# Three fp32r products for the query, key and value projection of a windowed-attention network, its weights split while the stage before ends, and another order of calls

## The chip, the cores and the metric

The kernel runs on one core of one Trainium2 chip. A core has five engines with queues of their own, which meet only at semaphores: TensorE (PE in the profile; its weight loads are PEld), VectorE (DVE), ScalarE (ACT), GpSimd (POOL) and SyncE (SP), whose queue issues the transfers. The metric is device time in microseconds (us): the median of the runs that are shown.

## The reference, cut to what matters

The input is x of shape (2, 1024, 128). Two sublayers follow each other, each with a residual sum and a layer norm on either side. The first is causal attention with 16 heads of 64, to which a small graph network on the same attention matrix is added. The second, which the change is about, has DEPTH = 2 layers of this form:

```
_layer(x):
    h = shift_token(x)                  # the upper 64 features come from the token before
    q, k, v = split(h @ wqkv)           # 128 -> 3 * 512
    q, k = l2norm(q)*qs, l2norm(k)*ks   # per head of 64, 8 heads
    q, k = rotary_xpos(q, k)
    o = local_attention(q, k, v)        # windows of 64, look back one window
    x = x + o @ wo
    h = layernorm(shift_token(x))*g + b
    a, g = split(h @ w1 + b1)           # 128 -> 2 * 341
    x = x + (a * gelu(g)) @ w2 + b2
x = x + layernorm(L0_attn(layernorm(x)));  x = x + layernorm(L0_ffn(layernorm(x)))
```

## The kernel before

**First part.** 32 heads (16 heads for each of 2 sequences) pass through a loop `for t in range(NH + 2)`, written out on each engine. All large products there are made of fp32r products: an operand is split into a part that fp32r holds and the rest (hi and lo), and hi*hi, hi*lo and lo*hi are summed in PSUM. In the last two turns, t = 32 and 33, no head starts any more; what is left of heads 30 and 31 runs out, and the second part's first block starts beside it.

**Second part.** The tokens form 16 blocks of 128, and with two layers there are 32 blocks a = 0..31. Four of them are a group g, for which the feed-forward part runs at once. The loop `for k in range(NA + 1)` (NA = 32) works as a pipeline: in turn k, block k has its scores, softmax and transposed weights, block k+1 is transposed (qkT), block k+2 is projected, squared and rotated, and block k-1 gets its attention output and projection. On PE a turn is: `scores2(k)` (lines 941 and 944), `qkv(k+2)` (801, 802, 807), `qkT(k+1)` (927), `av2(k-1)` (974), `eT(k)` (955), `proj2(k-1)` (989). On ACT: `exps` (1321, eight activations), `square` (1226), copies out of PSUM (`qkT` 1309, `outT` 1339, `values2` 1300, `eT` 1331). On DVE: `softmax` (1938 and 1942, the row maximum of each half), `norms` (1926), `normalise` (1951 and 1953, for each half), `squares` (1787), `rotate` (1801, 1803, 1807), `add` (1964). On POOL: `squares` (1514).

The feed-forward calls of a group are spread over the turns by a small table:

```
def due(k, o):
    q, r = divmod(k - 6, 4)
    q -= o // 4
    return [q] if k < NA and r == o % 4 and 0 <= q < NG else []
```

So k = 6, 10, 14, ... has the token shift and layer norm of a group (`shift`, `norm`: 1579 to 1592, with a POOL power at 1412) and the `down` product of the group before (1987); k = 7, 11, ... has `hT` and two gates; k = 8, 12, ... has the third gate (1015), `gelu` (1362 and 1363) and `up(g, 0)`; k = 9, 13, ... has `up(g, 1)` and `up(g, 2)` (DVE 1979). The text calls these four kinds of turn the norm turn, the gate turn, the gelu turn and the up turn. In k = 0 to 5, where no group is due, the layer norms that lead from the first sublayer to the second are done for the second sequence (`onward_stats` and `onward_rest`). `xT(g)` transposes a group's X and copies it shifted by a token into a buffer HT (1220 and 1221).

What sets the order: each engine executes its calls in the order in which they are written, and waits at the head of its queue for the semaphores that a call names. All feed-forward products share one PSUM bank, FB; `fb_before` gives for each use of it the step before, which must have read the bank out. The projection is three fp32 matmuls of 512 columns, each of which the profile shows as two instructions.

## Time and profile before

| | |
|---|---|
| median of 3 runs | 1457.83 us (1454.03 to 1460.81) |
| profiled execution | 1456.49 us, of which span 1454.4 us |
| first part, about | 0 to 1005 us |
| second part, about | 1005 to 1454 us |
| busy over the span: PE, DVE, ACT, POOL | 93%, 84%, 69%, 28% |
| granted TensorE clock, mean | 0.981 of full speed |

Times in the profile count from the start of the span. A matmul's end is modelled and reaches into the next one's start, so the pace of PE is read from start to start. "Idle before, releaser" is how long an engine stood still in front of an instruction, and whose semaphore came last. A share of busy time is a mean over stages with different limits, so the rows further down are taken from single turns of the loop.

### The profile page before, as it was taken

What the parts mean: (1) busy time and instruction counts of PE and PEld (TensorE: products, weight loads), DVE (VectorE), ACT (ScalarE), POOL (GpSimd) and SP (SyncE); (2) the same over time, 40 slices, a digit from 0 to 9 for tenths busy, and PEclk for the clock granted to TensorE, in tenths of its full rate; (3) what the DMA queues carried; (4) which work ended last, traced back from release to release, by engine and by line L of the source; (5) the groups of instructions that cost most, each with busy time, mean ns of one, the idle gap of its engine ahead of it and who ended that gap; (6) DMA issues with size and microseconds to landing.
All of it is one profiled execution on the core that took longest, in us unless ns stands there. A gap on an engine that the chain in (4) does not pass through costs nothing. (4 is left out here: it accounts for less than half of the span.)

```text
span 1454.4 us, 27979 instructions
## 1 busy us (share of the span) xinstructions
PE 1352.3 (93%) x9344; PEld 1062.2 (73%) x9344; DVE 1222.5 (84%) x3713; ACT 1002.5 (69%) x2376; POOL 405.8 (28%) x482
## 2 busy tenths in 40 slices
PE   6999999999999999999999999998888999999886
PEld 4678887888888888888788788875555666665663
DVE  6588998899889988999899988976888887887875
ACT  3467776777777777777777777764567778778573
POOL 1022333221321232334324343233223422222211
PEclk9899999999999999999999999999789999999999
DMA  5021111211121121111211123202200101101000
GB/s 141 4 48 38 39 34 42 43 30 34 41 45 30 30 47 42 30 30 40 50 31 30 34 45 72 53 23 65 49 16 20 23 20 23 23 19 23 23 12 22
DMA packets 40666, 53.24 MB, mean 37 GB/s; under 512 B 11679, under 2 KB 23883, under 8 KB 40523
## 3 DMA queue, kind: packets, MB, share of 16 engines
q1 hardware_dynamic: 40522, 51.46, 15.4%
q8 instruction: 74, 1.21, 0.4%
q14 instruction: 70, 0.57, 0.1%
HBM read 9.89 MB, written 1.05 MB: 8 GB/s over the span
## 5 line engine op out<-in xcount | busy, mean ns | idle before, releaser
L1164 ACT ACTIVATE t<-PS 128x512 f32<-128x512 f32 (+3 forms) x384 | 190.1, 495 | 67.8 <-DVE PS L1675 33.1
L1688 DVE TENSOR_TENSOR t<-t 128x512 fp32r<-128x512 f32 (+3 forms) x384 | 211.8, 555 | 7.0 <-ACT t L1165 7.0
L1165 ACT ACTIVATE t<-PS 128x512 fp32r<-128x512 f32 (+3 forms) x384 | 190.2, 495 | 0.0
L1321 ACT ACTIVATE t<-PS,t 128x128 f32<-128x128 f32 x256 | 113.3, 463 | 68.8 <-DVE t L1942 68.8
L745 PE MATMUL PS<-t 128*128 128x512 f32 (+3 forms) x384 | 138.3, 360 | 23.3 <-ACT t L1198 21.6
L1514 POOL TENSOR_TENSOR t<-t 128x16 f32<-128x16 f32 x32 | 92.9, 2902 | 230.8 <-DVE t L1789 230.8
L1478 POOL TENSOR_TENSOR t<-t 128x256 f32<-128x256 f32 x64 | 39.3, 614 | 411.9 <-DVE t L1708 391.0
L664 PE MATMUL PS<-t 128*128 128x512 f32 (+3 forms) x384 | 137.9, 373 | 2.3 <-DVE t L1663 0.9
L694 PE MATMUL PS<-t 128*128 128x512 f32 (+3 forms) x384 | 138.1, 360 | 1.4 <-ACT t L1165 1.1
L1660 DVE CUSTOM_DVE_ANT_0 PS<-PS,t 128x256 f32<-128x256 f32 (+3 forms) x256 | 125.5, 491 | 16.3 <-PE PS L664 15.6
L695 PE MATMUL PS<-t 65*128 65x512 f32 (+3 forms) x384 | 134.6, 351 | 0.0
L710 PE MATMUL PS<-t 128*66 128x512 f32 (+3 forms) x384 | 131.3, 342 | 0.0
L711 PE MATMUL PS<-t 128*66 128x512 f32 (+3 forms) x384 | 130.0, 339 | 0.0
L746 PE MATMUL PS<-t 128*128 128x512 f32 (+3 forms) x384 | 129.5, 346 | 0.0
L712 PE MATMUL PS<-t 128*66 128x512 f32 (+3 forms) x384 | 128.7, 339 | 0.0
L1412 POOL TENSOR_TENSOR t<-t 128x4 f32<-128x4 f32 (+1 forms) x36 | 31.7, 881 | 258.2 <-DVE t L1586 258.2
L745 PEld LDWEIGHTS PS<-t 128*128 128x128 f32 x384 | 72.3, 188 | 41.8 <-ACT t L1198 26.1
L1675 DVE TENSOR_TENSOR PS<-PS,t 128x128 f32<-128x128 f32 x256 | 73.9, 297 | 26.3 <-PE PS L695 24.4
L694 PEld LDWEIGHTS PS<-t 128*128 128x128 f32 x384 | 73.2, 191 | 26.7 <-ACT t L1165 11.9
L1663 DVE TENSOR_REDUCE t<-PS 128x1 f32<-128x512 f32 x128 | 87.2, 682 | 5.7 <-PE PS L664 5.7
L664 PEld LDWEIGHTS PS<-t 128*128 128x128 f32 x384 | 71.5, 192 | 19.2 <-DMA t<-t 7.1
L1685 DVE SCALAR_TENSOR_TENSOR t<-t 128x128 f32<-128x128 f32 x256 | 75.0, 293 | 11.8 <-ACT t L1164 11.8
(211 smaller groups left out, 3728.4 us busy)
## 6 DMA issues: line engine op xcount, KB each, us to landing
t<-t SPq DMA_DIRECT2D x184, 128.0 KB, 2.2
t<-t SPq DMA_DIRECT2D x62, 256.0 KB, 3.4
t<-in_c_rot SPq DMA_DIRECT2D x4, 512.0 KB, 5.8
t<-in_L_ffn_wqkv SPq DMA_DIRECT2D x2, 768.0 KB, 6.1
t<-in_L_attn_Wv SPq DMA_DIRECT2D x2, 512.0 KB, 7.3
out<-t SPq DMA_DIRECT2D x4, 256.0 KB, 2.3
t<-in_L_ffn_w SPq DMA_DIRECT2D x2, 341.0 KB
t<-in_L_attn_x SPq DMA_DIRECT2D x2, 256.0 KB, 3.2
```

The costliest lines, as they stand in the source:

```text
L664: e.matmul(bank(b)[:, 0:hi - lo], Q1[r][:, ib * P:(ib + 1) * P], K1[r][:, lo:hi], start=True, stop=True).then_inc(p_max.up((t, k)), 1)
L694: e.matmul(b[:, 0:n], K1[r][:, jb * P:(jb + 1) * P], Q1[r][:, i0:i0 + n], start=True, stop=False)
L695: e.matmul(b[:, 0:n], K2[r][:, jb * P:(jb + 1) * P], Q2[r][:, i0:i0 + n], start=False, stop=True).then_inc(p_sc.up((t, k)), 1)
L710: e.matmul(dst, VH[r][:, jb, :], Eh[:, o:o + n], start=(jb == 0), stop=False)
L711: e.matmul(dst, VL[r][:, jb, :], Eh[:, o:o + n], start=False, stop=False)
L712: m = e.matmul(dst, VH[r][:, jb, :], El[:, o:o + n], start=False, stop=(jb == 4 * c + 3))
L745: e.matmul(dst, F2[:, jb, :], Eh[:, o:o + n], start=(jb == 0), stop=False)
L746: e.matmul(dst, F2[:, jb, :], El[:, o:o + n], start=False, stop=False).then_inc(p_hop.up((t, k)), 1)
L1164: e.activation(Es[:, k % NS, 0:n], b[:, 0:n], ACT.Exp).then_inc(a_es.up((t, k)), 1)
L1165: e.activation(Eh[:, o:o + n], b[:, 0:n], ACT.Exp).then_inc(a_eh.up((t, k)), 1)
L1660: e.tensor_tensor_reduce(s, s, cmx[:, 4 * P - (hi - lo):4 * P], -1.0, FAR, ALU.add, ALU.min, accum_out=n[:, c, ib:ib + 1]).then_inc(d_max. ...
L1688: e.tensor_tensor(El[:, o:o + n], Es[:, k % NS, 0:n], f32(Eh[:, o:o + n]), ALU.subtract).then_inc(d_el.up((t, k)), 1)
```

## The change

The projection of the second part takes the form of the products of the first. The group's shifted X is split into `HTh` and `HTl`: ACT copies the transposed group into `HTh` (the conversion to fp32r) and DVE subtracts it from PSUM into `HTl` (`low`). The weights are split into `Wh` and `Wl`: ACT converts (`apart_hi`), POOL subtracts (`split`), a third of 512 columns at a time, for layer 0 in turn t = 31 of the head loop and for layer 1 in turn k = 13. Each fp32 matmul becomes three fp32r matmuls (`product`). Both layers' weights use one buffer, V keeps 4 blocks instead of 8, and buffers change places; two memsets go. The second half of the diff writes the calls of the second part in another order on PE, ACT, DVE and POOL.

```diff
-                tok = HT[b][:, kb * P:(kb + 1) * P]
-                e.matmul(bank(QB), tok, wqkv[l][:, 0:512], start=True, stop=True)
-                e.matmul(bank(KB), tok, wqkv[l][:, 512:1024], start=True, stop=True).then_inc(p_qk.up(a), 1)
+                def product(b, i):
+                    cols = slice(512 * i, 512 * i + 512)
+                    q.wait_ge(*w_w[l, i])
+                    e.matmul(bank(b), hi, Wh[:, cols], start=True, stop=False)
+                    e.matmul(bank(b), hi, Wl[:, cols], start=False, stop=False)
+                    return e.matmul(bank(b), lo, Wh[:, cols], start=False, stop=True)
+                product(QB, 0)
+                product(KB, 1).then_inc(p_qk.up(a), 1)
...
-                e.matmul(bank(VB), tok, wqkv[l][:, 1024:1536], start=True, stop=True).then_inc(p_v.up(a), 1)
+                product(VB, 2).then_inc(p_v.up(a), 1)
...
+            def apart_hi(l):          # ACT
+                q.wait_ge(ld[f"wqkv{l}"], 16)
+                if l:
+                    q.wait_ge(*p_v[15])
+                for i in range(3):
+                    cols = slice(512 * i, 512 * i + 512)
+                    e.copy(Wh[:, cols], wqkv[:, cols]).then_inc(a_w.up((l, i)), 1)
...
+            def split(l):             # POOL
+                if l == 0:
+                    q.wait_ge(*p_sc[NH - 2, NTL - 1])
+                for i in range(3):
+                    cols = slice(512 * i, 512 * i + 512)
+                    q.wait_ge(*a_w[l, i])
+                    e.tensor_tensor(Wl[:, cols], wqkv[:, cols], f32(Wh[:, cols]), ALU.subtract).then_inc(w_w.up((l, i)), 1)
...
+            def low(g, bk=FB):        # DVE
+                hi, lo = HTh[g % 2], HTl[g % 2]
+                q.wait_ge(*a_xT[g])
...
+                    for T in (HTh, HTl):
+                        e.tensor_copy(T[1][64:P, 0:1], f32(T[0][64:P, 512:513]))
...
+                e.tensor_tensor(lo[0:64, 0:512], bank(bk)[0:64, :], f32(hi[0:64, 0:512]), ALU.subtract)
+                e.tensor_tensor(lo[64:P, 1:513], bank(bk)[64:P, :], f32(hi[64:P, 1:513]), ALU.subtract).then_inc(d_xl.up(g), 1)
...
@@ ACT, the loop of the second part
                 exps(k)
                 for g in due(k, 2):
                     gate(g, 2)
+                if k + 2 < NA:
+                    square(k + 2)
+                if k == 13:
+                    apart_hi(1)
                 for g in due(k, 1):
                     hT(g)
+                qkT(k + 1, 0)
                 if k + 2 < NA:
-                    square(k + 2)
-                for g in due(k, 2):
-                    gelu(g)
-                qkT(k + 1, 0)
+                    values2(k + 2)
                 outT(k - 1)
                 for g in due(k, 1):
                     gate(g, 1)
-                if k + 2 < NA:
-                    values2(k + 2)
                 eT(k)
-                qkT(k + 1, 1)
                 for g in due(k, 4):
                     if g + 4 < NG:
                         xT(g + 4)
+                qkT(k + 1, 1)
                 for g in due(k, 1):
                     gate(g, 0)
+                for g in due(k, 2):
+                    gelu(g)
@@ DVE, the loop of the second part
+                softmax(k)
                 if k < 6:
                     onward_stats(8 + 4 * (k // 3), k % 3, 4)
-                softmax(k)
+                for g in due(k, 3):
+                    up(g, 1)
+                if k in (3, 6):
+                    low(1 + k // 3)
                 norms(k + 1)
                 for g in due(k, 0):
                     norm(g)
                 normalise(k)
                 for g in due(k, 4):
                     down(g)
+                if k < 6:
+                    onward_rest(8 + 4 * (k // 3), k % 3, 4)
                 if k + 2 < NA:
                     squares(k + 2)
-                for g in due(k, 3):
-                    up(g, 1)
                 if k + 2 < NA:
                     rotate(k + 2)
+                add(k - 1)
+                for g in due(k, 4):
+                    if g + 4 < NG:
+                        low(g + 4)
+                for g in due(k, 3):
+                    up(g, 2)
                 for g in due(k, 2):
                     up(g, 0)
-                for g in due(k, 3):
-                    up(g, 2)
...
-                if k < 6:
-                    onward_rest(8 + 4 * (k // 3), k % 3, 4)
-                add(k - 1)
```

On PE, `gate(g, 2)` and `qkT(k+1, 0)` move ahead of `qkv(k+2)`, `gate(g, 1)` behind `eT(k)`, `up(g, 2)` ahead of `qkT(k+1, 1)` and `xT(g+4)` ahead of `proj2(k-1)`. On POOL, `shift(g)` and the norm's power come first in a turn, `part` (the rotary tables of layer 1, turns 8 to 11) behind them. In turn t = 32 DVE has `low(0)` and `low(1)` ahead of `graph2b(31)`.

How the instructions stand on DVE in turn k = 1, from the end of one rotation (1807 before, 1865 after) to the next softmax. Before, the statistics (BN_STATS) and the rest of the layer norm:

```order
L1579 BN_STATS t<-t 128x6 x4
L1583 BN_AGGR t<-t 128x2 x4
L1586 TENSOR_SCALAR t<-t 128x4
L1938 TENSOR_REDUCE t<-PS 128x4
L1942 TENSOR_TENSOR t<-t 128x4
L1938 TENSOR_REDUCE t<-PS 128x4
L1942 TENSOR_TENSOR t<-t 128x4
L1926 TENSOR_TENSOR t<-t 128x512
L1927 TENSOR_SCALAR t<-t 128x4x2
L1951 RECIPROCAL t<-t 128x4
L1953 TENSOR_TENSOR t<-t 128x512
```

and after, with the softmax's maximum at 1996, `norms` at 1984 and `normalise` at 2009:

```order
L1996 TENSOR_REDUCE t<-PS 128x4
L2000 TENSOR_TENSOR t<-t 128x4
L1996 TENSOR_REDUCE t<-PS 128x4
L2000 TENSOR_TENSOR t<-t 128x4
L1621 BN_STATS t<-t 128x6 x4
L1625 BN_AGGR t<-t 128x2 x4
L1628 TENSOR_SCALAR t<-t 128x4
L1984 TENSOR_TENSOR t<-t 128x512
L1985 TENSOR_SCALAR t<-t 128x4x2
L2009 RECIPROCAL t<-t 128x4
L2011 TENSOR_TENSOR t<-t 128x512
```

The statistics have moved from ahead of the softmax to behind it.

On ACT in the gelu turn k = 12, from the third gate (1357) to the next turn's exponentials. Before:

```order
L1357 ACTIVATE t<-PS,t 85x512
L1226 ACTIVATE t<-PS 128x1024
L1362 ACT_TABLE_LOAD
L1362 ACTIVATE t<-t 128x1024
L1363 ACTIVATE t<-t 85x512
L1309 COPY t<-PS 128x512
L1339 COPY t<-PS 128x512
L1300 COPY t<-PS 128x512
L1331 COPY t<-PS 128x512 x2
L1309 COPY t<-PS 128x4x128
L1321 ACT_TABLE_LOAD
```

and after, with the gate at 1385, the square at 1252 and the gelu at 1390 and 1391:

```order
L1385 ACTIVATE t<-PS,t 85x512
L1252 ACTIVATE t<-PS 128x1024
L1337 COPY t<-PS 128x512
L1328 COPY t<-PS 128x512
L1367 COPY t<-PS 128x512
L1359 COPY t<-PS 128x512 x2
L1337 COPY t<-PS 128x4x128
L1390 ACT_TABLE_LOAD
L1390 ACTIVATE t<-t 128x1024
L1391 ACTIVATE t<-t 85x512
L1349 ACT_TABLE_LOAD
```

The gelu has moved behind the five copies, the last of which (1337, qkT of the next block) is what the next scores wait for.

On DVE in the up turn k = 17, from its softmax to `squares`. Before, where the instruction 1979 is `up`:

```order
L1942 TENSOR_TENSOR t<-t 128x4
L1926 TENSOR_TENSOR t<-t 128x512
L1927 TENSOR_SCALAR t<-t 128x4x2
L1951 RECIPROCAL t<-t 128x4
L1953 TENSOR_TENSOR t<-t 128x512
L1951 RECIPROCAL t<-t 128x4
L1953 TENSOR_TENSOR t<-t 128x512
L1787 TENSOR_REDUCE t<-t 128x16
L1789 TENSOR_SCALAR t<-t 128x16
L1979 SCALAR_TENSOR_TENSOR t<-PS,t 128x512
```

and after, where `up` is 2037:

```order
L2000 TENSOR_TENSOR t<-t 128x4
L2037 SCALAR_TENSOR_TENSOR t<-PS,t 128x512
L1984 TENSOR_TENSOR t<-t 128x512
L1985 TENSOR_SCALAR t<-t 128x4x2
L2009 RECIPROCAL t<-t 128x4
L2011 TENSOR_TENSOR t<-t 128x512
L2009 RECIPROCAL t<-t 128x4
L2011 TENSOR_TENSOR t<-t 128x512
L1845 TENSOR_REDUCE t<-t 128x16
L1847 TENSOR_SCALAR t<-t 128x16
```

`up(g, 1)` has moved from behind `squares` to right behind the softmax.

## Rows read from the trace of the kernel before

**Rows 1.** Windows: us, then busy (instructions) of each engine, clock, DMA share, GB/s.
```profile
1034.00:1048.00 14.00, 13.96 (x72) 9.40 (x74) 12.38 (x32) 7.61 (x24) 3.91 (x2) 0.55 0.09 20
1089.00:1140.00 51.00, 45.18 (x425) 30.46 (x422) 40.95 (x87) 38.10 (x105) 16.94 (x8) 1.00 0.09 19
1206.00:1256.00 50.00, 47.21 (x432) 32.63 (x431) 41.26 (x86) 37.90 (x104) 12.96 (x6) 1.00 0.10 22
```

**Rows 2.** Timeline of DVE: start, length; first reduction of each softmax, turns 16 to 20.
```profile
1221.60 0.69 DVE L1938 TENSOR_REDUCE t<-PS 128x4 f32<-128x512 f32 x1
...
1234.92 0.69 DVE L1938 TENSOR_REDUCE t<-PS 128x4 f32<-128x512 f32 x1 [1.40 <-PE PS L944]
...
1247.03 0.68 DVE L1938 TENSOR_REDUCE t<-PS 128x4 f32<-128x512 f32 x1
...
1260.28 0.68 DVE L1938 TENSOR_REDUCE t<-PS 128x4 f32<-128x512 f32 x1
...
1271.80 0.69 DVE L1938 TENSOR_REDUCE t<-PS 128x4 f32<-128x512 f32 x1
```

**Rows 3.** Timeline of PE, turn 17: scores, projection in fp32, qkT, up, av2.
```profile
1233.46 0.39 PE L941 MATMUL PS<-t 128*128 128x512 bf16 x1 [0.30 <-ACT t L1309]
...
1236.14 1.12 PE L801 MATMUL PS<-t 128*128 128x512 f32 x2
...
1238.82 0.60 PE L927 MATMUL PS<-t 128*128 128x128 f32 x4
...
1239.26 1.02 PE L1021 MATMUL PS<-t 128*128 128x512 f32 x2
...
1240.21 1.15 PE L974 MATMUL PS<-t 128*64 128x64 f32 x32
```

**Rows 4.** Timeline of PE, first part: from one fp32r product to the fourth.
```profile
609.25 0.40 PE L710 MATMUL PS<-t 128*66 128x512 f32 x1
...
609.94 0.40 PE L694 MATMUL PS<-t 128*128 128x512 f32 x1
```

**Rows 5.** Waits between 1008 and 1090 us: total us, times, longest.
```profile
DVE t L1951 <- ACT t L1321: 7.8, 12, 0.9
```

**Rows 6.** Timeline of DVE, turn 2: statistics, then the first reduction of the softmax.
```profile
1040.78 0.87 DVE L1579 BATCH_NORM_STATS2 t<-t 128x6 f32<-128x128 f32 x4
...
1042.17 0.69 DVE L1938 TENSOR_REDUCE t<-PS 128x4 f32<-128x512 f32 x1
```

**Rows 7.** Timeline of DVE: a sum of 512 columns with one operand in PSUM.
```profile
1254.57 0.68 DVE L1987 TENSOR_TENSOR t<-t,PS 128x512 f32<-128x512 f32 x1
```

**Rows 8.** Timeline of ACT, turns 16 and 17: gelu, a copy, exponentials, square.
```profile
1227.64 1.28 ACT L1362 ACT_TABLE_LOAD   x1
...
1230.42 0.56 ACT L1309 COPY t<-PS 128x512 f32<-128x512 f32 x1
...
1233.42 1.28 ACT L1321 ACT_TABLE_LOAD   x1
...
1235.84 0.46 ACT L1321 ACTIVATE t<-PS,t 128x128 f32<-128x128 f32 x1 [1.14 <-DVE t L1942]
...
1239.34 1.04 ACT L1226 ACTIVATE t<-PS 128x1024 f32<-128x1024 f32 x1
```

**Rows 9.** Timeline of DVE: rotations; from one to the next are turns 10 and 14.
```profile
1140.97 1.22 DVE L1801 TENSOR_TENSOR t<-PS,t 128x1024 f32<-128x1024 f32 x1
...
1155.94 1.22 DVE L1801 TENSOR_TENSOR t<-PS,t 128x1024 f32<-128x1024 f32 x1
...
1192.21 1.21 DVE L1801 TENSOR_TENSOR t<-PS,t 128x1024 f32<-128x1024 f32 x1
...
1206.29 1.22 DVE L1801 TENSOR_TENSOR t<-PS,t 128x1024 f32<-128x1024 f32 x1
```

**Rows 10.** Timeline of POOL: a table's part in turn 9.
```profile
1143.34 1.26 POOL L1507 TENSOR_TENSOR t<-t 128x512 f32<-128x512 f32 x1
```

**Rows 11.** Timeline of DVE: the idle stretch of turn t = 32.
```profile
995.03 0.69 DVE L1749 TENSOR_TENSOR t<-PS,t 128x512 f32<-128x512 f32 x1 [3.43 <-PE PS L759]
```

More of the change, by code:

```diff
@@ L201, in program @@
             tabl.append((tile(4 * 512) if l else area_qk).rearrange("p (f k s d) -> p f k s d", f=2, k=8, s=2))
-        HT = [HT0, tile(NT + 2)]
+        H = tile(512).rearrange("p (k d) -> p k d", k=4)
+        sc8 = [tile(8) for _ in range(3)]
+        HT1, sq = tile(NT + 2), tile(1024)
+        HTh, HTl = [[T[:, 513 * i:513 * i + 513].bitcast(F32R) for i in range(2)] for T in (HT0, HT1)]
         KT = [tile(4 * (NT + DH)).rearrange("p (c n) -> p c n", c=4) for _ in range(NB)]
         QT = [tile(512).rearrange("p (c n) -> p c n", c=4) for _ in range(2)]
-        V = tile(8 * 512).rearrange("p (k n) -> p k n", k=8)
+        V = tile(4 * 512).rearrange("p (k n) -> p k n", k=4)
         VS = tile(8 * 512).rearrange("p (k n) -> p k n", k=8)
@@ L208, in program @@
         ss = [tile(16) for _ in range(3)]
-        sc8 = [tile(8) for _ in range(3)]
         nmx = [tile(8) for _ in range(2)]
@@ L347, in program @@
         a_xT = signal("a_xT", groups)
+        d_xl = signal("d_xl", groups)
+        thirds = [(l, i) for l in range(DEPTH) for i in range(3)]
+        a_w = signal("a_w", thirds)
+        w_w = signal("w_w", thirds)
         a_sq = signal("a_sq", blocks)
@@ L970, in av2 @@
                 for c in range(4):
-                    for w, v in enumerate((VS, V)):
+                    for w, v in enumerate((VS[:, kb, :], V[:, a % 4, :])):
                         for j in range(2):
@@ L1038, in tensor @@
                 scores2(k)
+                for g in due(k, 2):
+                    gate(g, 2)
                 if k in (3, 6):
@@ L1042, in tensor @@
                     shift(g)
-                for g in due(k, 2):
-                    gate(g, 2)
+                qkT(k + 1, 0)
+                for g in due(k, 4):
+                    down(g)
+                for g in due(k, 1):
+                    hT(g)
                 if k + 2 < NA:
                     qkv(k + 2)
-                for g in due(k, 1):
-                    hT(g)
-                for g in due(k, 4):
-                    down(g)
-                qkT(k + 1, 0)
                 for g in due(k, 3):
@@ L1054, in tensor @@
                 av2(k - 1)
-                for g in due(k, 1):
-                    gate(g, 1)
                 for g in due(k, 2):
@@ L1059, in tensor @@
                 eT(k)
-                qkT(k + 1, 1)
+                for g in due(k, 1):
+                    gate(g, 1)
                 for g in due(k, 3):
                     up(g, 2)
-                proj2(k - 1)
+                qkT(k + 1, 1)
                 for g in due(k, 4):
@@ L1066, in tensor @@
                         xT(g + 4)
+                proj2(k - 1)
                 for g in due(k, 1):
@@ L1296, in values2 @@
                 q.wait_ge(*p_v[a])
[L1297 to L1300 removed]
+                q.wait_ge(*p_o[a - 4])
+                if a >= 4:
+                    q.wait_ge(*vs_ready(a - 4))
+                e.copy(V[:, a % 4, :], bank(VB)).then_inc(a_vv.up(a), 1)
             def qkT(a, i):
@@ L1377, in scalar @@
                     gate(g, 2)
+                if k + 2 < NA:
+                    square(k + 2)
+                if k == 13:
+                    apart_hi(1)
                 for g in due(k, 1):
                     hT(g)
+                qkT(k + 1, 0)
                 if k + 2 < NA:
-                    square(k + 2)
-                for g in due(k, 2):
-                    gelu(g)
-                qkT(k + 1, 0)
+                    values2(k + 2)
                 outT(k - 1)
@@ L1394, in scalar @@
                         xT(g + 4)
+                qkT(k + 1, 1)
                 for g in due(k, 1):
                     gate(g, 0)
+                for g in due(k, 2):
+                    gelu(g)
             shift(7, 6)
@@ L1527, in gpsimd @@
                     part(0, t - NH + 2, 1)
+                if t == NH - 1:
+                    split(0)
                 if 2 <= t < 6:
@@ L1552, in gpsimd @@
             for k in range(NA + 1):
-                if k < 6:
-                    k0 = 8 + 4 * (k // 3)
-                    power(("mid", k % 3, k0), k0, k0 + 4)
-                if 8 <= k < 12:
-                    part(1, (k - 8) // 2, (k - 8) % 2)
+                if k == 13:
+                    split(1)
                 for g in due(k, 0):
@@ L1561, in gpsimd @@
                     power(("h", g), 0, 4)
+                if 8 <= k < 12:
+                    part(1, (k - 8) // 2, (k - 8) % 2)
+                if k < 6:
+                    k0 = 8 + 4 * (k // 3)
+                    power(("mid", k % 3, k0), k0, k0 + 4)
                 if k + 2 < NA:
@@ L1886, in vector @@
                 share(t - 1, 1)
+                if t == NH:
+                    low(0, 0)
+                    low(1, 1)
                 scores(t, 6)
```

71 lines of the change are left out of this document (39 added, 32 removed).

## The prediction

> **What bounds the kernel now.** I read the windows by stage first, because the page's mean (PE 93% busy) mixes two parts with different limits. The change touches the second part, the last 450 us. There are two kinds of stretch in it. In turns 0 to 5 PE has slack and even half its clock: between 1034 and 1048 us the granted clock is 0.55 [rows 1]. What sets the pace is DVE, busy 12.38 of 14.0 us; its only real idle time is that before `normalise`, where it waits for the exponentials: 7.8 us in 12 waits, two for each of six turns, so 1.3 us a turn [rows 5]. From turn 6 on, where the feed-forward calls are spread in, all three engines are nearly full: in 50 us PE is busy 47.2, DVE 41.3, ACT 37.9, at full clock [rows 1]. So next I read turn by turn, from one softmax to the next [rows 2]: the gelu turn takes 13.32 us, the up turn 12.11, the norm turn 13.25, the gate turn 11.52; together 50.2, and this pattern repeats. Each has another limit. The gelu turn is ACT's: exponentials, square, gelu, five copies, and when the last copy ends (the table load stands right behind it, 1233.42), the next scores and 1.5 us later the next softmax follow at 1234.92 [rows 2, 8]. In the up turn PE is full from 1233.46 on [rows 3]. In the norm turn it is DVE, whose layer norm is added to its usual work.
>
> **The projection itself.** From the first of the three fp32 matmuls to what follows are 1238.82 - 1236.14 = 2.68 us [rows 3]. Three fp32r products of 512 columns take 609.94 - 609.25 = 0.69, 0.23 each [rows 4]; nine are 2.07, with the 0.1 lost in front of the first as now 2.17. PE sheds 0.51 a block, 16 us over 32 blocks, and this is the upper end of what the products alone can give. How much of it shows depends on the turn: nothing where DVE or ACT is last.
>
> A rule of the Trainium skill (TensorE: Matmul & The Clock Gate, Back-to-back issue gap) gives an isolated matmul N / 2.4 + 2.5 ns at full clock, 216 ns for 512 columns; the trace shows 230. By the rule nine products would be 1.94, another 0.13 a block, 4 us of PE time in all, nearly all of it off the path below. I keep the trace's number.
>
> **Start of the second part.** The first two projections stand alone on a chain (projection, square, rotation) and give their 0.5 each: -1.0. `low(0)` and `low(1)` on DVE go into a stretch of 3.43 us in which it stands idle [rows 11]; two times 1.5 (price below) just fit, between 0 and +0.5, taken as 0. The weights of layer 0 cost ACT three copies of 128x512 in the middle of the last head, 0.5 each (a copy of that size is 0.56 long and overlaps the next a little [rows 8]). ACT is, by its queue, near the limit of that stretch, so between 0 and +1.5, taken as +1.0. POOL's three subtractions (1.26 each by [rows 10], 3.8 us) lie in its idle time.
>
> **Turns 0 to 5.** The statistics (1.39, [rows 6]) move from ahead of the softmax to behind it. They then lie in the time in which DVE waits for the exponentials, which start 0.92 after the softmax does and last 3.50 (1234.92, 1235.84, 1239.34) [rows 2, 8]. They cover the 1.3 us of idle time nearly whole: six turns, at most -7.8, taken as -7.0. The rest of the norm stays on DVE's queue, as before. What is late next is DVE itself, without idle time; PE, which gets nothing new to do there, stays hidden with its slow clock. Turn 3 gets `low(2)`.
>
> **What `low` costs.** Two operations of 512 columns with one operand in PSUM, 0.68 each [rows 7], and two copies of one column: 1.5 us on DVE. It stands right ahead of the next softmax (or right behind it), and in these turns DVE is last, so all of it counts: +1.5 for turn 3, and +1.5 in each of the norm turns 10, 14, 18 and 22: +6.0. In turn 6 it lies in the chain to the first group's shift, from 0 to +1.5, taken as +0.5.
>
> **The gelu turn** (6 of them, 8 to 28). The stretch from the table load to the first copy behind the gelu is 2.78 us (1227.64 to 1230.42) [rows 8]. It moves behind the last copy. Counted from the softmax at 0, the last copy now ends at 11.82 (1233.42 - 1221.60); then at 9.04. The scores go off at once, but the next softmax doesn't: `up(g, 0)` stands ahead of it on DVE and needs the gelu, which ends at 9.04 + 2.78 = 11.82. With 0.68 for `up` the softmax starts at 12.5 instead of 13.32: -0.8. The second table load (1.28) is over at 13.1, before the exponentials (12.5 + 0.92). So a stall of ACT goes and one of DVE comes.
>
> A page of the Trainium skill (ScalarE: Activation LUTs, What ACT_TABLE_LOAD costs) puts a switch at 1283 ns and 1380 ns of drain, 2.66 us. The trace has the load of 1.28 us and both activations within 2.78 us, without room for a drain.
>
> **The up turn** (6). Its scores start 3.46 before its softmax. On PE the scores take 2.68, qkT 0.44, the projection 2.17, `up` 0.95 [rows 3]: `up(g, 1)` can be read at 6.24 + 0.05 behind the scores' start, 2.8 behind the softmax. DVE comes to it after 1.6 (two reductions of 0.69 [rows 2] and two small products) and stands still for 1.2; behind it are queued `norms` and `normalise`, for which PE's `eT` waits. The exponentials end 4.4 behind the softmax anyway, so of the 1.9 us put in, only 0.6 show; against this `up(g, 1)` (0.68) is gone from its old place. -0.1 a turn, with ends of -0.7 and +1.2.
>
> **The gate turn** (6, 7 to 27). `hT` on ACT moves behind the square, for which DVE waits, and `gate(g, 0)` stays last on PE: -0.3, with ends -0.65 and 0. **The norm turn**: no change but `low`, and in turn 10 POOL's `part` no longer stands ahead of the norm's power: 1155.94 - 1140.97 = 14.97 against 14.08 in turn 14 [rows 9], -0.9 once. The split of layer 1's weights in turn 13 costs ACT 1.5 us and POOL 3.8, both ahead of what needs them by my count: 0 to +1.
>
> **The sum.** -1.0 + 1.0 at the start; -7.0 + 1.5 in turns 0 to 5; +0.5 in turn 6; +6.0 for `low`; 6 * (-0.8 - 0.1 - 0.3) = -7.2; -0.9 in turn 10. Together -7.1. The profiled execution took 1456.5 us (span 1454.4 and 2.1 around it), which gives 1449.4; it lies 1.3 below the median of 1457.83, within the spread of the three runs. I predict 1449. The products themselves thus show little: PE is not last in most turns, and the four norm turns with `low` give back nearly all that the other turns win.
>
> **Rivals.** (A) PE's own time is the limit more than my walk has it, since its queue is full in the up turn. Then the 16 us count in full beside the 5.5 of turns 0 to 5: 1456.5 - 16 - 5.5 = 1435. For it: 47.2 of 50 us busy [rows 1]. Against it: modelled ends overstate this, and DVE and ACT end last in two turns of four. (B) The new waits bite: in the up turn DVE's stall shows in full (+1.2 instead of -0.1) and the gelu turn wins nothing; 6 * (1.3 + 0.8) = 12.6, 1462. For it: DVE is in line with three engines there. Against it: the exponentials cover most of the stall. (C) The table loads. If each load brought a pause of its own length behind it (1.3 us), the gelu would end at 13.1, `up` at 13.8, and the exponentials would wait for the second load until 15.7 instead of starting at 13.4: 2.3 a gelu turn, 14 us, 1463. Against it stand [rows 8]. That is what the drain on the page just named would do. (D) Slower: with less work PE's granted clock falls in the full turns too, as it does between 1034 and 1048. At half clock the 12 us of PE work in such a window become more than it holds; with some 10% slack around it I take 4 us for each. If one came every 40 us from turn 6 on, 7 in 300 us would make +28: 1477. [...] (E) The products hide wholly and the gains in turns 0 to 5 are eaten by `low` and the weights: no change, 1456.
>
> **How the numbers follow.** My forecast has 50%, A 20%, B 13%, C 3%, D 10%, E 4%. My walk through the turns has an error of some 1 us for each four turns, so the forecast's own range is 1443 to 1456. For 8 of 10 the range reaches from A to just above B: 1434 to 1463. A measurement of this kernel tells about 0.5%, 7 us, from no change: faster is below 1450.5, which is six tenths of the forecast and A, 50%; slower is above 1465, D and 1% of B, 11%; within lies the rest, 39%.
>
> **What would show it.** Right: turns 0 to 5 are 12.6 us from softmax to softmax, without DVE idle time ahead of `normalise`; the gelu turn is 12.5, with DVE waiting 0.5 us or more for the gelu; in the up turn DVE waits about 1 us for PE ahead of `up(g, 1)`; norm turns with `low` are near 14.8, that of turn 26 without it; nine products take 2.1 to 2.2 us; the first part is as long as now but for 1 us. Wrong: granted clocks near 0.5 beyond turn 6 (D), `low` at other than 1.5 us or beside a wait of DVE (the four norm turns then cost less), waits for POOL's weights or for V's transfers, or a first part that grew by more than 2 us.

## The result, and the profile after

The changed kernel takes 1454.29 us in the median of 19 runs (1450.04 to 1457.7), the one before 1457.61 (19 runs). The ratio is 0.9974, with a 95% interval of 0.9963 to 0.9985: a small gain that is real, 3.3 us. The profiled execution took 1454.84 us against 1456.49, its span is 1452.9 against 1454.4. The forecast was 1449, from a sum of -7.1 us, more than twice the gain that came.

Read the turns as before. Below is DVE's timeline (start, length, line, operation, idle time in front and who ended it): the first reduction of the softmaxes of turns 16 to 20.

```profile
1220.82 0.69 DVE L1996 TENSOR_REDUCE t<-PS 128x4 f32<-128x512 f32 x1 [0.43 <-PE PS L959]
...
1233.49 0.68 DVE L1996 TENSOR_REDUCE t<-PS 128x4 f32<-128x512 f32 x1
...
1244.95 0.68 DVE L1996 TENSOR_REDUCE t<-PS 128x4 f32<-128x512 f32 x1
...
1259.97 0.69 DVE L1996 TENSOR_REDUCE t<-PS 128x4 f32<-128x512 f32 x1
...
1271.12 0.69 DVE L1996 TENSOR_REDUCE t<-PS 128x4 f32<-128x512 f32 x1 [0.44 <-PE PS L959]
```

The gelu turn takes 12.67, the up turn 11.46, the norm turn 15.02, the gate turn 11.15, together 50.30. By [rows 2] they took 50.20. Three turns became shorter and one longer, and the sum stayed. The projections on PE are as forecast; this is its timeline in turn 16, nine products from 1223.32 to what follows at 1225.59, 2.27 us, 0.23 from one to the next:

```profile
1223.32 0.47 PE L812 MATMUL PS<-t 128*128 128x512 f32 x1
1223.63 0.40 PE L813 MATMUL PS<-t 128*128 128x512 f32 x1
...
1225.26 0.40 PE L814 MATMUL PS<-t 128*128 128x512 f32 x1
1225.59 1.15 PE L989 MATMUL PS<-t 128*64 128x64 f32 x32
```

The windows of [rows 1], of after (us, then busy time and instructions of PE, PEld, DVE, ACT, POOL, then the granted clock, DMA share, GB/s):

```profile
1034.00:1048.00 14.00, 12.05 (x109) 9.53 (x110) 13.64 (x37) 9.19 (x27) 4.29 (x2) 0.88 0.10 20
1089.00:1140.00 51.00, 45.05 (x413) 33.32 (x410) 41.90 (x89) 38.08 (x103) 17.11 (x9) 0.93 0.10 22
1206.00:1256.00 50.00, 47.40 (x444) 36.14 (x444) 42.48 (x89) 38.08 (x104) 13.17 (x7) 0.97 0.10 22
```

In turns 1 and 2 DVE is now busy 13.64 of 14.00 us, so its idle time there is gone, as meant. In the full turns the clock is a little below 1.

Where the time lies, in us of the profiled executions. "Head 31" runs from ACT's table load at the start of turn t = 31 to the one at its end; the turns are counted from softmax to softmax; the end is what follows the last softmax. Two experiments told of below stand beside it: the new order alone, and the new products alone.

| stretch | before | after | order alone | products alone | forecast of after - before | found |
|---|---|---|---|---|---|---|
| head 31 | 15.28 | 18.44 | 15.27 | 20.01 | +1.0 | +3.2 |
| to softmax 0 | 39.70 | 38.56 | 40.83 | 39.20 | -1.0 | -1.1 |
| turns 0 to 5 | 79.75 | 74.85 | 72.51 | 82.25 | -5.5 | -4.9 |
| turn 6 | 14.16 | 16.20 | 13.34 | 15.72 | +0.5 | +2.0 |
| six gate turns | 70.17 | 68.21 | 69.19 | 71.48 | -1.8 | -2.0 |
| six gelu turns | 79.88 | 76.16 | 78.95 | 82.03 | -4.8 | -3.7 |
| six up turns | 73.59 | 69.11 | 71.75 | 76.57 | -0.6 | -4.5 |
| norm turns 10, 14, 18, 22 | 53.01 | 61.61 | 54.67 | 61.08 | +5.1 | +8.6 |
| turns 26 and 30 | 28.65 | 28.63 | 28.63 | 28.62 | 0 | 0 |
| end | 40.47 | 41.94 | 40.43 | 40.47 | 0 | +1.5 |
| sum | 494.7 | 493.7 | 485.6 | 517.4 | -7.1 | -1.0 |

What precedes head 31 is the same code in every kernel and ended between 955.1 and 963.8 us in the 14 profiles taken since, a scatter that has nothing to do with the change. So profiles are compared by such stretches, and whole kernels by their medians.

### The profile page after: what moved, and what is told of

It is laid out like the page before. It is cut to its first block and busy times, and to the rows that moved or that the text cites. A ratio compares the mean times of both kernels' runs of the same rounds, so it can differ in the third digit from the quotient of the medians.

```text
span 1452.9 us, 28230 instructions
## 1 busy us (share of the span) xinstructions
PE 1341.0 (92%) x9440; PEld 1079.2 (74%) x9440; DVE 1235.4 (85%) x3743; ACT 1006.0 (69%) x2382; POOL 418.3 (29%) x488
## 3 DMA queue, kind: packets, MB, share of 16 engines
q8 instruction: 75, 1.23, 0.4%
HBM read 9.89 MB, written 1.05 MB: 8 GB/s over the span
```

## The experiments

The theory when they began: the order of the calls wins, the products do not; `low` costs more than all products save, because it stands where DVE is last, and POOL's subtractions cost DVE time. Rivals: PE is the limit after all; the order is what disappoints; the dips of PE's clock eat the gain.

**Order alone, products alone.** The first is the kernel before with the loops of the second part in the new order, the second the changed kernel with the old order.

> The kernel before with the new order of calls in the second part on PE, ACT, DVE and POOL; its projection stays three fp32 matmuls, and nothing is split. Theory 1 (DVE and ACT set the pace of most turns, and DVE's new work eats what the order gives): turns 0 to 5 lose 6.6 us together, each gelu turn 0.6, each gate turn 0.35, each up turn only 0.1 to 0.2 (PE's `up` product comes 0.5 later than with fp32r, and DVE stands still for it), nothing is added in the norm turns nor in the last head; about 1443 to 1446, a ratio near 0.991, faster than the changed kernel. Rival (PE's time is what counts, the products give the gain): without them the kernel lies at or above the changed one, 1455 to 1458.

> The changed kernel with the old order of calls in the second part's loops; `low` stands behind the softmax in turns 3 and 6 and at the end of the four norm turns, the weights' split in turn 13 at the same engines' queues. Theory 1: `low` adds 1.7 us in six turns (10), the last head costs 3 us more, the products give back some 0.5 us only in the six up turns, where PE is full; 1462 to 1468, slower than both kernels. Rival (PE counts): 16 us of PE time gone, 1445 to 1450.

Measured: order alone 1449.98 us (6 runs), ratio 0.9934 (0.9918 to 0.995); products alone 1480.4 us (4 runs), ratio 1.0148 (1.0132 to 1.0164). So the order alone is faster than both together, and the products alone make the kernel slower by some 22 us. The table says where. The order wins 7.2 us in turns 0 to 5, another 1.4 between the table load ahead of softmax 0 and that softmax, 1.2 in turns 6 and 7, and only 1.7 in all turns from 8 on: turns 16 to 19 take 50.23 against 50.20. In this profile 2.5 us are lost again ahead of that table load, where the order changes nothing and PE's clock was 0.83 between 985 and 1005 us instead of 1.00. The products alone win nothing in any of the turns from 8 to 25: the windows of the gelu turn 16, the gate turn 19, the gelu turn 20 and the up turn 21 are

```profile
1238.58:1253.02 14.44, 12.53 (x104) 9.09 (x103) 9.94 (x19) 12.12 (x28) 2.90 (x1) 0.88 0.09 19
...
1282.12:1294.34 12.22, 9.73 (x86) 7.03 (x84) 9.19 (x17) 9.48 (x26) 2.90 (x1) 0.86 0.10 21
1294.34:1307.64 13.30, 11.08 (x104) 7.94 (x103) 9.84 (x18) 12.12 (x28) 2.90 (x1) 1.00 0.10 21
1307.64:1319.75 12.11, 11.96 (x120) 8.63 (x119) 10.59 (x20) 7.56 (x23) 3.24 (x2) 1.00 0.06 12
```

At clock 1.00 they last 13.30 and 12.11, what they lasted before. Where the clock is 0.86 or 0.88 they last 0.7 to 1.1 longer than that. Only with both do the gelu, up and gate turns shrink by 0.65, 0.65 and 0.37, in turns 16, 17 and 19; the order alone gives 0.16 and 0.15 of the first two and nothing of the third. In the gelu turn PE was busy 11.58 of 13.32 us in the old order, with the order alone in all of its 13.16; there PE is last, and only then do its 0.51 us a block count. In the up turn the new order makes DVE wait for the projection and the `up` product behind it, 1.54 us with the order alone and 1.05 with the products. Each part alone hides for the most part behind the other's limit.

**The weights prepared later.** `apart_hi(0)` and `split(0)` are moved together behind the head.

> The changed kernel with the split of layer 0's weights moved: ACT's three copies stand in turn t = 32 behind its share of head 31, POOL's three subtractions at the end of turn t = 31. Theory 1 (of the 3.5 us by which the last head grew, 1.4 are ACT's copies and about 2 a slowing of DVE while POOL subtracts): head 31 is as long as before, its DVE instructions take their old times, and 2.5 to 3.5 us are gone: near 1451, if the weights are ready when the first projection starts, about 9 us later. Rival (the growth is scatter of the run): head 31 grows here too, and the time is that of the changed kernel, 1454.

Measured: 1456.39 us (11 runs), ratio 0.9986 (0.9971 to 1.0002), no gain. Head 31 is 15.28 again, so all 3.16 came from these two. But the stretch up to softmax 0 grew from 38.56 to 40.97. DVE's and POOL's rows at the new place:

```profile
993.61 1.50 DVE L1784 TENSOR_TENSOR t<-t 128x256 fp32r<-128x256 f32 x1
995.14 0.22 DVE L1837 CAST t<-t 64x1 fp32r<-64x1 f32 x2
995.37 0.68 DVE L1838 TENSOR_TENSOR t<-PS,t 64x512 fp32r<-64x512 f32 x1
...
992.32 3.92 POOL L1547 TENSOR_TENSOR t<-t 128x512 fp32r<-128x512 f32 x3 [4.70 <-ACT t L1247]
```

Beside POOL's subtractions L1784 takes 1.50 instead of 0.42, and it is what PE's next graph step waits for; `low`, with an operand in PSUM, keeps its 0.68. The rest, 1.3 us, goes with a dip of PE's clock (0.76 between 985 and 1005 us, 0.91 in the changed kernel); the kernel with the order alone has one there too (0.83). That it is the dip's cost was not tested.

**Without `low`.** DVE's two subtractions and the product lo * W_hi are left out (the output lacks that term), a copy of one column stays.

> The changed kernel without DVE's two subtractions in `low` and without the product lo*Wh that uses them (two products instead of three, so the result leaves out the lower part of x). Theory 1: DVE loses 1.4 us in turns 3, 6, 10, 14, 18 and 22, and PE's `up` comes 0.7 earlier in the up turns, of which DVE's stall gives back at most 0.5 each: 8.4 plus up to 3, so 1443 to 1446. Rival (PE counts): 0.69 us for each of 32 blocks, 22 us, 1432, and the gate and gelu turns get shorter too.

Measured: 1446.37 us (5 runs), ratio 0.9912 (0.9899 to 0.9926). The norm turns 18 and 22 are 13.55 instead of 15.02: `low` and its product cost 1.5 in each, and since a product less for PE leaves the norm turns as they are (next experiment), it is `low`. Turn 6 is 1.8 shorter, but at clock 0.88 instead of 0.79. The changed kernel with idle products (told of below), the same up to turn 6, has 15.37 there at clock 0.89: 1.0 more than without `low`.

**Two products.** `low` stays, hi * W_lo is left out.

```diff
-                    e.matmul(bank(b), hi, Wl[:, cols], start=False, stop=False)
```

> The changed kernel with two of the three products: x_hi*W_hi and x_lo*W_hi stay, x_hi*W_lo is left out (the output lacks that term); all copies, subtractions and the order of the calls stay. PE sheds 0.23 us for each third, 0.69 us a block. Theory L (the pace of a turn is set by DVE in the norm turns and in turns 0 to 5, by PE elsewhere only in part): the norm turns stay at 15.0 and turns 0 to 5 at 12.3 and 11.5; in the gelu, up and gate turns, where taking 0.51 a block from PE gave 0.49, 0.50 and 0.40 between the order-only kernel and the changed one, at most 0.3 to 0.7 each come off; 24 turns of 31 are of one of these kinds or stand in the first part, the sum lies between -3 and -9 us, about 1449. Rival P (PE is the limit throughout): 32 blocks by 0.69 are 22 us, 1432. Rival N (PE never the limit): 1454, no change.

Measured: 1452.05 us (8 runs), ratio 0.9961 (0.9945 to 0.9978). With 0.69 us a block less for PE the norm turns stay at 15.0, the gelu and up turns lose 0.1 and 0.2, and three gate turns become longer. Their windows, turns 15 and 19:

```profile
1205.25:1217.52 12.27, 10.41 (x84) 7.30 (x84) 9.19 (x17) 9.48 (x26) 2.90 (x1) 0.86 0.10 21
1256.38:1268.68 12.30, 10.45 (x84) 7.27 (x84) 9.20 (x18) 9.48 (x26) 2.90 (x1) 0.86 0.11 23
```

12.3 against 11.15, at clock 0.86. So PE's time is not what sets the whole, and the prediction's rival A is out.

**What slows head 31.** POOL's subtractions alone moved behind the head, ACT's copies left; and the subtractions replaced by copies.

> The changed kernel, with ACT's three copies of layer 0's weights where they are (in the middle of the last head), and POOL's three subtractions moved behind that head's last graph step. To be read: the time between the two exp-table loads of the last heads (15.28 before the change, 18.44 with it, 15.28 where both were moved away). Theory S (POOL's subtractions slow DVE's work beside them): it falls to 16.3 or less, ACT's own 1.0 to 1.2 at most being left, and DVE's L1730 takes 0.6 each there again. Rival A (ACT's copies of 1.67 us are what stands in the chain): it stays above 17.4. In all 1453 by the first, 1454.5 by the second.

> The changed kernel with POOL's three subtractions for each layer replaced by copies of W_hi (so W_lo is wrong: the difference is left out), at the same places. It has one operand in SBUF instead of two. Theory S2 (what slows DVE is that both engines read two operands from SBUF): the last head's stretch between the table loads falls from 18.44 to about 16.3, DVE's operations beside it keep their 0.6 or lose little. Rival S1 (any work of POOL beside a DVE operation with two SBUF operands slows it): a copy may itself take 0.8 to 1.3 us, and DVE's operations beside it take 1.0 or more as now; the stretch stays near 18. Time 1452.5 against 1454.5.

Measured: 1452.78 us (10 runs), ratio 0.9959 (0.994 to 0.9978), and 1452.58 us (10 runs), ratio 0.9961 (0.9946 to 0.9976). Head 31 takes 977.99 - 961.67 = 16.32 with POOL's work away, so ACT's copies cost 1.04 and POOL's subtractions 2.12. DVE's timeline in this place, first before, then after with POOL's row, then with POOL's copies:

```profile
969.50 0.68 DVE L1688 TENSOR_TENSOR t<-t 128x512 fp32r<-128x512 f32 x1
970.10 0.42 DVE L1742 TENSOR_TENSOR t<-t 128x256 fp32r<-128x256 f32 x1
970.43 1.29 DVE L1688 TENSOR_TENSOR t<-t 128x512 fp32r<-128x512 f32 x2
```

```profile
968.94 1.76 DVE L1730 TENSOR_TENSOR t<-t 128x512 fp32r<-128x512 f32 x1
970.63 1.49 DVE L1784 TENSOR_TENSOR t<-t 128x256 fp32r<-128x256 f32 x1
972.04 2.36 DVE L1730 TENSOR_TENSOR t<-t 128x512 fp32r<-128x512 f32 x2
...
968.87 4.38 POOL L1547 TENSOR_TENSOR t<-t 128x512 fp32r<-128x512 f32 x3 [7.15 <-ACT t L1247]
```

```profile
969.85 1.07 DVE L1730 TENSOR_TENSOR t<-t 128x512 fp32r<-128x512 f32 x1
970.84 0.82 DVE L1784 TENSOR_TENSOR t<-t 128x256 fp32r<-128x256 f32 x1
971.59 1.70 DVE L1730 TENSOR_TENSOR t<-t 128x512 fp32r<-128x512 f32 x2
...
969.76 2.38 POOL L1547 CAST t<-t 128x512 fp32r<-128x512 f32 x3 [7.14 <-ACT t L1247]
```

The kernel with the copies leaves out the lower part of the weights. The same four operations take 2.39 us alone, 5.61 beside subtractions and 3.59 beside copies. So the copy slows DVE too: per us of POOL's work DVE loses 0.74 beside a subtraction and 0.50 beside a copy, and the subtractions themselves last longer, 4.38 against 3.75 in turn 13. Both theories were half right: one operand less helps, but does not free DVE. In all, head 31 is 16.43 with copies, nearly what ACT's copies alone leave.

**`low` in the gate turn.** On DVE it moves from the end of a norm turn to behind `norms` of the next turn, and PE's `hT`, whose bank it reads, moves behind `av2`. `xT(3)` moves to the end of turn 6.

```diff
@@ DVE
                 norms(k + 1)
+                for g in taken(k - 1):      # 3 for k = 7, g + 4 in the gate turns
+                    low(g)
@@ PE
-                for g in due(k, 1):
-                    hT(g)
                 if k + 2 < NA:
                     qkv(k + 2)
...
                 av2(k - 1)
+                for g in due(k, 1):
+                    hT(g)
```

> The changed kernel with low(3) to low(7) moved on DVE from the end of the norm turn to behind the norms of the gate turn that follows, where DVE waits 0.45 and 0.86 us for the exponentials; PE's hT moves behind av2 there, because its bank is read by low; xT(3) stands at the end of turn 6. Theory L (low costs because it stands where DVE is last): the norm turns 14, 18, 22 fall from 15.0 to 13.5, turn 10 by 1.5, turn 6 from 16.2 to 13.5; the gate turns grow by at most 0.5 (1.77 of work less 1.3 of waiting). Sum -1.5*4 - 2.7 + 5*0.4 = -6.7, about 1447.5. Rival P (PE is full in the norm turns, 13.9 of 15.0 busy, and in the gate turns behind them): half of it or less comes off, 1451 or more, and PE shows no idle time in front of its norm turn's work. Rival H (the later hT delays the gates): gate or gelu turns grow by 1 us or more, 1453.

Measured: 1445.48 us (6 runs), ratio 0.9923 (0.9893 to 0.9952). The norm turns 18 and 22 are 13.27 and 13.25, turn 6 is 13.91, the gate turns grow by 0.15 to 0.52. DVE's timeline in turn 19 shows `low` (L1838 to L1840) where it waited 0.45 and 0.86 for the exponentials; behind it there is no idle time any more in front of L2010:

```profile
1251.54 0.17 DVE L1986 TENSOR_SCALAR t<-t 128x8 f32<-128x8 f32 x1
1251.74 0.21 DVE L1838 CAST t<-t 64x1 fp32r<-64x1 f32 x2
1251.97 0.68 DVE L1839 TENSOR_TENSOR t<-PS,t 64x512 fp32r<-64x512 f32 x1
1252.66 0.70 DVE L1840 TENSOR_TENSOR t<-PS,t 64x512 fp32r<-64x512 f32 x1
1253.39 0.18 DVE L2010 RECIPROCAL t<-t 128x4 f32<-128x4 f32 x1
```

Before the move, the waits in turn 19 of the changed kernel were these:

```profile
1262.80 0.18 DVE L2009 RECIPROCAL t<-t 128x4 f32<-128x4 f32 x1 [0.45 <-ACT t L1349]
...
1264.56 0.18 DVE L2009 RECIPROCAL t<-t 128x4 f32<-128x4 f32 x1 [0.86 <-ACT t L1349]
```

The theory held. In the full turns the products now pay: turns 16 to 19 take 48.89 us, against 50.23 with the order alone. For the whole kernel that isn't shown. The medians are 1445.5 and 1450.0, but the intervals of the two ratios (0.9893 to 0.9952, 0.9918 to 0.995) overlap, and from head 31 on the two profiles take 485.5 and 485.6 us. What the full turns give is lost in head 31 (19.94 in this profile, at clock 0.94, against 15.27), by `low(2)` in turn 3 (1.3) and in the end (1.5, a dip).

**Three more steps on top of it.** First the layer 0 weights (ACT's copies ahead of `gelu2`, POOL's subtractions at the end of turn 31); then also POOL's `part` in turns 8, 9, 11 and 12; then also `up(g, 1)` behind `norms` on DVE.

> The kernel with low in the gate turns (1445.5 us), and the weights of layer 0 prepared later: ACT's three copies ahead of gelu2 in the last head, where ACT waits 1.63 us for POOL (they take 1.67), POOL's three subtractions behind that head's last graph step. Theory (both slow the head by being beside or ahead of its work: 1.04 from ACT's copies, 2.12 from POOL's subtractions): the stretch between the last two exp-table loads of the heads falls from 19.9 in that kernel's profile (18.44 in the changed one) to 15.3 to 15.5, the stretch behind it grows by 0.5 at most, and the time falls by 2.5 to 3 us, to about 1443. Rival (the work is only passed on: POOL's 3.8 us then stand ahead of the last graph step of the next stretch, as they did where both were moved behind share): the stretch behind grows by 1.2 or more, 1444.5 or above.

> As the kernel before it, and POOL's four table products (part, 1.3 us each) in turns 8, 9, 11 and 12 instead of 8 to 11. Theory (a DVE operation with two operands in SBUF that stands beside POOL's loses about as long as it shares): in turn 10, DVE's L1634 takes 1.1 instead of 2.08 and the turn 13.3 instead of 14.2; the other turns keep their length to 0.2, in all -0.9, about 1442. Rival (the cost goes wherever the product goes): turn 11 or 12 grows by 0.7 to 0.9, no change.

> As the kernel before it, and on DVE in the up turn up(g, 1) behind the norms instead of ahead of them. DVE stands still for 1.05 us ahead of up(g, 1), and the norms are 0.86. Theory B' (this stall stands in the path to eT): the up turn falls from 11.47 to 10.7, six times, -4.6, about 1437.5. Rival E' (the exponentials cover it: normalise waits for them in any case, and with 0.69 us less PE work in the two-product kernel the up turn was only 0.2 shorter): 11.3 to 11.47, 0 to -1 in all, about 1441.5.

Measured: 1445.39 us (ratio 0.9921, 0.9903 to 0.9939), 1445.52 (0.9917, 0.9901 to 0.9932) and 1444.27 (0.9906, 0.9888 to 0.9925), 6 runs each. By medians they are one and the same as the kernel before them. The local effects are there. Head 31 is 15.27 in the first, but what follows up to the table load ahead of softmax 0 is 36.56 instead of 35.08. In turn 10 of the changed kernel DVE's and POOL's rows were

```profile
1147.39 2.08 DVE L1634 TENSOR_SCALAR t<-t 128x128 f32<-128x128 f32 x4 [1.12 <-POOL t L1442]
...
1147.33 1.30 POOL L1537 TENSOR_TENSOR t<-t 128x512 f32<-128x512 f32 x1
```

and without `part` beside it, in the second, that operation is 1.12 and the turn 13.25 instead of 14.22:

```profile
1145.50 1.12 DVE L1635 TENSOR_SCALAR t<-t 128x128 f32<-128x128 f32 x4 [1.12 <-POOL t L1443]
```

But three gate turns of that kernel were at clock 0.87. Here are turns 11, 15 and, at full clock, 19:

```profile
1153.87:1166.71 12.84, 12.84 (x108) 9.40 (x107) 10.95 (x22) 9.60 (x26) 5.78 (x3) 0.87 0.10 22
1204.96:1217.92 12.96, 12.96 (x108) 9.39 (x107) 10.79 (x22) 9.62 (x26) 2.90 (x1) 0.87 0.10 22
1255.32:1266.79 11.47, 11.22 (x108) 8.10 (x107) 10.79 (x22) 9.60 (x26) 2.90 (x1) 1.00 0.11 24
```

The third step shortens the up turn by 0.2, not 0.8: the exponentials covered all but 0.2 of DVE's stall of 1.05, as its second theory had it.

**Idle products for PE.** Are the dips due to too little work for PE? Three products are added ahead of the projection in the gate turns and four in turn 31, on the last kernel and on the changed one.

```diff
+                if a % 4 == 1 and a > 8:
+                    q.wait_ge(*w_w[l, 0])
+                    fill(hi, 3)          # e.matmul(bank(QB), hi, Wh[:, 0:512]), three times
                 product(QB, 0)
```

> The kernel with up(g, 1) behind the norms (1444.3 us), and idle work for PE added: three fp32r products of 512 columns (0.23 each) ahead of the projection in each gate turn, four ahead of eT in turn 31, all into a bank that the next product overwrites, so nothing else changes. In that kernel the granted clock fell to 0.87 in turn 23, which was 12.72 instead of 11.5, and to 0.74 in turn 27, 13.3 instead of 12.4. Theory D (PE's clock falls where it is given less to do): turn 23 is 11.4 to 11.6 at clock 1.00 and no other gate turn falls; 0.1 at most is added to a gate turn; about 1443. Rival (the dips are chance, or the 0.69 shows): gate turns grow to 11.8 to 12.2 where PE is last, or dips stay; 1444 to 1448.

> The changed kernel with the same idle products. In it the clock was 0.55 and 0.60 in turn 31 from 6 us behind the last softmax, and what follows that softmax took 41.9 us against 40.5 before. Theory D: that stretch is 40.5 again, no dip in turn 31, the gate turns stay at 11.1 to 11.3; about 1453 against 1454.3. Rival (chance): the dip stays or another turn has it, 1454 to 1457.

Measured: 1446.57 us (6 runs), ratio 0.9915 (0.9886 to 0.9944), and 1454.65 us (12 runs), ratio 0.9963 (0.9945 to 0.9981). No gain. In the first, turns 11 and 23 are at clock 0.87 (13.54 and 13.44 us), one more than without the added work, and the other gate turns grow by 0.5 to 0.6. In the second the dip in turn 31 is gone, but another comes later in the end. The windows, of after in turn 31 and of this kernel 18 us behind its last softmax:

```profile
1416.96:1420.96 4.00, 4.00 (x15) 2.67 (x13) 0.29 (x1) 1.65 (x3) 0.00 (x0) 0.57 0.00 0
```

```profile
1428.60:1434.60 6.00, 5.04 (x13) 2.14 (x12) 4.67 (x17) 2.17 (x4) 1.01 (x1) 0.72 0.01 1
```

The end takes 42.2 us instead of 40.5, as with the dip in turn 31 (41.9). The rival has it: with the added work the dips stand elsewhere, they are not gone. But one profile of each kernel can't tell a dip that the kernel brings from one that an execution happens to have. In the 19 runs of the changed kernel the mean clock goes from 0.978 to 0.985, so its dips differ from run to run too.

## Why the prediction was wrong

By its own steps, each with what it measured:

- **The projection**: 2.27 us against 2.17 forecast. Right.
- **Turns 0 to 5**: the statistics were put at -7.0. With the order alone turns 0 to 5 give -7.2 and the start another 1.4, since turn 0's own statistics are moved as well; the step was right in mechanism and 1.6 too small. Turn 3 lost 1.27 to `low(2)` (1.5 forecast). In the changed kernel turn 0 stayed at 13.13 where the order alone had 12.07, at clock 0.81, which was not foreseen. The changed kernel with idle products, the same code up to there, has 12.07 at clock 0.92, so this belongs to the execution.
- **The last head**: +1.0 forecast, +3.2 found. This is the first step that failed. ACT's copies were right at 1.04. "POOL's three subtractions (1.26 each, 3.8 us) lie in its idle time" was wrong: they do, but DVE pays 2.1 us for them. The length in [rows 10] told of POOL's time only. No dip explains the step: the clock of this head is 0.91 here, but the kernel with idle products has 18.45 at clock 1.00.
- **The start**: -1.0 forecast. In this profile the first projections give nothing: the table load ahead of softmax 0 stands 35.98 behind that of head 31, 35.73 before. `low(0)` and `low(1)` took 1.73 each, and PE's clock was 0.91 between 985 and 1005 us instead of 1.00. With the same code at clock 1.00, in the kernel with idle products, the distance is 35.07: the step gives 0.7 of its 1.0, and in the profile of the changed kernel the slower clock took it. That the stretch to softmax 0 is 1.1 shorter all the same is the statistics of turn 0.
- **`low`**: 1.5 forecast, 1.77 in turns 18 and 22. In turn 6, where it stands ahead of the shift, it was taken at 0.5 of a possible 1.5; the turn grew by 2.0, with the clock at 0.79, and by 1.2 at clock 0.89.
- **Turn 10 and `part`**: -0.9 forecast, about 0 found. The 0.9 by which [rows 9] are longer for turn 10 were read as `part` standing ahead of the norm's power. The power waited for DVE there, not for `part`: the 0.9 lie in the end of turn 9, which took 13.01 where the other up turns take 12.12. There `part` stood beside the last step of a rotation on DVE, which took 2.27 instead of 1.23 (its rows are in the last section). Turn 9 lost the 0.9; in turn 10 `part` came to stand beside the norm's last step on DVE, which took 2.08 instead of 1.12, and the turn grew by 2.7, that is 1.0 more than `low`. The cost was passed on. The split of layer 1 in turn 13 cost 0.2 there and another 0.6 in turn 14, where `norms` waited for a POOL operation behind it; the bound of 0 to 1 held.
- **The gelu turn**: -0.8 forecast, -0.62 found. The last copy ends 9.03 behind the softmax (9.04 forecast), the gelu 11.91 (11.82), and DVE waits 0.74 for it. Right, and 0.2 too large. **The gate turn**: -0.3 forecast, -0.37 in turns 15, 19 and 23.
- **The up turn**: -0.1 forecast, -0.65 found. In the first rows below, DVE's stall of 1.05 ahead of `up(g, 1)` is near the 1.2 forecast, but less of it shows: both reciprocals of `normalise` follow without waiting, the second 4.87 behind the softmax (1238.36) where it stood 4.59 behind it before, after a wait of 0.86 for the exponentials. So 0.3 show, not 0.6, against the 0.68 of `up(g, 1)` at its old place, and the last step of the rotation behind it takes 1.23 instead of 1.39. "In the up turn PE is full" was true, but PE did not set the old turn: with the products alone it is still 12.11 long. The row of six erred to the other side by 3.9 us, of which 0.9 are `part`, gone from turn 9; 3.0 are this step.
- **The end**: 0 forecast, +1.5 found, from one dip of PE's clock to half.

```profile
1235.00 0.16 DVE L2000 TENSOR_TENSOR t<-t 128x4 f32<-128x4 f32 x1
1236.21 0.75 DVE L2037 SCALAR_TENSOR_TENSOR t<-PS,t 128x512 f32<-128x512 f32 x1 [1.05 <-PE PS L1036]
1236.88 0.68 DVE L1984 TENSOR_TENSOR t<-t 128x512 f32<-128x512 f32 x1
...
1237.55 0.17 DVE L2009 RECIPROCAL t<-t 128x4 f32<-128x4 f32 x1
...
1238.36 0.17 DVE L2009 RECIPROCAL t<-t 128x4 f32<-128x4 f32 x1
```

The same second reciprocal before, with the softmax of this turn at 1234.92:

```profile
1239.51 0.18 DVE L1951 RECIPROCAL t<-t 128x4 f32<-128x4 f32 x1 [0.86 <-ACT t L1321]
```

So the sum failed on a term that it did not have, what POOL's work takes from DVE: 2.1 in head 31 and 0.9 for `part` (-0.9 forecast, about 0 found over turns 9 and 10), together 3.0 of the 6.1 us between -7.1 and -1.0. Dips of the clock in this one profile account for 2.6 (1.1 in turn 0, 1.5 at the end) and, by the kernel with idle products, for some 0.9 at the start and 0.8 in turn 6. The size of `low` in the norm turns accounts for 1.1, the gelu turns for 1.1, turn 14 for 0.6; the up turns give 3.0 back, the statistics of turn 0 another 1.4. That errors of this size cancel in part is luck. Rival D named such dips; its reason, less work for PE, isn't borne out: with idle products added there were as many. What triggers them stays open. Seen in one profile of each kernel is that between turns 7 and 26 neither the kernel before nor the order alone has a turn below clock 1.00, that the old order with the products has seven, that of the kernels with the new order and the products some have none there that costs time and others up to three gate turns, and that one costs 0.7 to 1.7 us.

## What to carry to other kernels

Changing an operation and changing the order around it are two changes: each alone can be worth nothing where the other's limit stands last, so build both halves before judging the pair. Work put on POOL was free here only where DVE did not work from SBUF beside it; in head 31 DVE lost by it half to three quarters of the time that POOL was busy. And a small operation on the engine that is last costs its whole length, while the same operation one turn later, in that engine's wait for another, costs a fifth: here that move was worth 8 us by the profiles, the products 1.7 us in four turns before `low` took them back.

## What the runs showed of the hardware

DVE and POOL slow each other where both work from SBUF: DVE's 512-column TENSOR_TENSOR went from 0.68 to 1.76 us beside POOL's subtraction and to 1.07 beside its copy, and a TENSOR_SCALAR over four 128x128 blocks from 1.12 to 2.08. Which of the two is slowed went by which had started: in turn 9 of the kernel before, POOL's `part` starts 0.07 us ahead of the last step of DVE's rotation, which takes 2.27; in turn 10 it starts 0.59 behind it, and the step takes its usual 1.23, but `part` 1.76 instead of 1.26:

```profile
1143.41 2.27 DVE L1807 TENSOR_TENSOR t<-t 128x1024 f32<-128x1024 f32 x1
...
1158.39 1.23 DVE L1807 TENSOR_TENSOR t<-t 128x1024 f32<-128x1024 f32 x1
```

```profile
1143.34 1.26 POOL L1507 TENSOR_TENSOR t<-t 128x512 f32<-128x512 f32 x1
...
1158.98 1.76 POOL L1507 TENSOR_TENSOR t<-t 128x512 f32<-128x512 f32 x1
```

Where DVE's operation has an operand in PSUM it was not slowed: in turn 13 of the changed kernel, POOL's subtractions (1188.41 to 1192.16) stand beside these two; the first is as long as in [rows 9]:

```profile
1189.63 1.21 DVE L1859 TENSOR_TENSOR t<-PS,t 128x1024 f32<-128x1024 f32 x1
1190.77 1.27 DVE L1861 TENSOR_TENSOR t<-PS,t 128x512 f32<-128x512 f32 x2
```

This is the rule of the Trainium skill (GPSIMD Engine Reference, Specifications), by which POOL's SBUF interfaces are shared with the vector engine and contend with instructions of it that run in a 2-port mode or have two SBUF inputs; the trace agrees for DVE's operations with two inputs in SBUF. The TENSOR_SCALAR has one, and in which mode it ran no trace shows. The prediction did not weigh it, and so had no term for DVE in the last head.

PE's granted clock fell to half for some 3 to 10 us at a time from turn 7 on, at places that differ from profile to profile. Even with the same code up to there, the mean clock of turn 0 was 0.81 in one profile and 0.92 in another. From turn 7 on a dip that showed in the time cost 0.7 to 1.7 us.
